# Conditioned two-layer block on eight cores: the third tile's tokens are also loaded by feature, and its statistics reach all partitions through DRAM

### What does this kernel compute?

```python
def reference(x, t, mask, ...):
    m = mask[:, :, None]
    shift, scale, gate_msa = split(silu(t) @ ada_w + ada_b, 3)
    norm = layernorm(x) * (1 + scale[:, None]) + shift[:, None]
    norm = where(m, norm, 0)
    fwd = gelu(norm @ ssm_w1 + ssm_b1) @ ssm_w2 + ssm_b2
    bwd = flip(gelu(flip(norm) @ bwd_w1 + bwd_b1) @ bwd_w2 + bwd_b2)
    x = x + gate_msa[:, None] * where(m, fwd + bwd, 0)
    shift, scale, gate = split(silu(t) @ ffada_w + ffada_b, 3)
    n = layernorm(x) * (1 + scale[:, None]) + shift[:, None]
    h = gelu_tanh(n @ ff_w1 + ff_b1)          # 512 -> 1024
    return x + gate[:, None] * (h @ ff_w2 + ff_b2)
```

### Which lines change?

The host sends the third tile a second time, by feature (`x2_by_feature`, 1 MB a core), and a DMA puts it into `xhat` once TensorE has turned the second tile out of it. The mean and `rstd` of the 512 tokens, which lie by partition, are stored to DRAM one number a token (two DMAs), and loaded back into every partition (two DMAs, 256 KB each, into `mean_all`). VectorE subtracts and multiplies by them with two instructions over 128x2048, then multiplies by the scale, four instructions over 128x512; this comes in between and behind the low parts of pipe `a`'s input, and before its hidden layer. `centre` and `turn_chunk` of the third tile are gone; the shift, the high cut and the low part of the third tile now read `xhat` instead of `ps_x`, and the copies that pipe `a` puts into `xhat` wait for the low parts. Besides this, `pick` and `spread` are made by one instruction each instead of four, and the 1 that was added to a column of biases is now added in `keep`. The branch for more than 288 masked tokens, not taken with this mask, is changed a little too.

```diff
+        mean_all = sb("mean_all", [P, 2, W])
...
+        stat_d = nc.dram_tensor("stat_rows", [2, W], F32).ap()
...
+            sp.wait_ge(b.x_turned, 2 * K)
+            sp.dma_start(xhat[:, :, :], x2_by_feature).then_inc(x2_turned_in, DMA)
             store_out(0)
             sp.wait_ge(out_stored[0], DMA)
             load_x(2)
+            sp.wait_ge(b.mean_done, 3 * J)
+            sp.wait_ge(b.rstd_ready, 6)
+            with nc.allow_non_contiguous_dma(reason="one number a token"):
+                sp.dma_start(stat_d[0:1].rearrange("o (j p) -> p (o j)", p=P), mean_var[:, :, 0]).then_inc(stat_stored, DMA)
+                sp.dma_start(stat_d[1:2].rearrange("o (j p) -> p (o j)", p=P), rstd[:, :]).then_inc(stat_stored, DMA)
+            for i in range(2):
+                sp.wait_ge(stat_stored, 2 * DMA)
+                sp.dma_start(mean_all[:, i, :], stat_d[i:i + 1].to_broadcast([P, W])).then_inc(stat_in, DMA)
             sp.wait_ge(a.x_turned, K)
...
             for k in range(K):
                 act.wait_ge(b.shifted, K * 2 + k + 1)
-                cut(y_hi[:, k, :], ps_x[k % 2][:, :]).then_inc(b.y_hi_ready, 1)
+                cut(y_hi[:, k, :], xhat[:, k, :]).then_inc(b.y_hi_ready, 1)
                 if k < M - RING - 3:
                     cut_ring(M + RING + 3 + k)
...
+            act.wait_ge(b.y_lo_ready, 3 * K)
             for f in range(K // 2):
                 cut(xhat[:, f, 0:CAP], ps_o[f][:, 0:CAP]).then_inc(so_copied, 1)
             for t in (2, 3):
@@ -606,17 +622,16 @@
...
-            def keep(i, table, bank, bias, first, end):
+            def keep(i, table, bank, bias, plus, first, end):
                 dve.wait_ge(first_done, i + 1)
                 bias = bias[:, first:end].rearrange("p (k o) -> p k o", o=1).to_broadcast([P, end - first, B])
-                nc.vector.tensor_tensor(table[:, first:end, :], bias,
-                                        bank[:, B * first:B * end].rearrange("p (k b) -> p k b", b=B), ALU.add
-                                        ).then_inc(kept, 1)
+                nc.vector.scalar_tensor_tensor(out=table[:, first:end, :], in0=bias, scalar=plus,
+                                               in1=bank[:, B * first:B * end].rearrange("p (k b) -> p k b", b=B),
+                                               op0=ALU.add, op1=ALU.add).then_inc(kept, 1)
                 dve.wait_ge(kept, i + 1)
...
-            keep(0, scaleT, ps_o[K - 1], scale_col, 0, K)
+            dve.wait_ge(columns_ready, 1)
+            keep(0, scaleT, ps_o[K - 1], scale_col, 1.0, 0, K)
...
                 if m == 2:
-                    for k in range(K):
-                        rows = slice(B * k, B * k + B)
-                        nc.vector.tensor_copy(
-                            spread[rows, :].rearrange("p (b q) -> p b q", q=PER),
-                            ident[rows, rows].rearrange("p (b o) -> p b o", o=1).to_broadcast([B, B, PER])
-                        ).then_inc(spread_ready, 1)
+                    dve.wait_ge(pick_ready, 1)
+                    nc.vector.tensor_copy(spread[:, :].rearrange("p (b q) -> p b q", q=PER),
+                                          pick[:, :].rearrange("p (b o) -> p b o", o=1).to_broadcast([P, B, PER])
+                                          ).then_inc(spread_ready, 1)
...
             dve.wait_ge(x_in[1], DMA)
             measure(b, 2, x_tile(2))
-            centre(b, 2, x_tile(2))
-            low_input(a, 0, (0, 1, 0, 1), ps_x, CAP)
+            low_input(a, 0, (0, 1, 0, 1), ps_x, CAP, (0, 1))
+            dve.wait_ge(x2_turned_in, DMA)
+            dve.wait_ge(stat_in, 2 * DMA)
+            nc.vector.tensor_tensor(xhat[:, :, :], xhat[:, :, :], mean_all[:, 0:1, :].to_broadcast([P, K, W]),
+                                    ALU.subtract).then_inc(x2_centred, 1)
+            low_input(a, 0, (0, 1, 0, 1), ps_x, CAP, (2,))
+            dve.wait_ge(x2_centred, 1)
+            nc.vector.tensor_tensor(xhat[:, :, :], xhat[:, :, :], mean_all[:, 1:2, :].to_broadcast([P, K, W]),
+                                    ALU.mult).then_inc(x2_normal, 1)
+            low_input(a, 0, (0, 1, 0, 1), ps_x, CAP, (3,))
+            dve.wait_ge(x2_normal, 1)
+            for k in range(K):
+                nc.vector.tensor_tensor(by_token(xhat[:, k, :]), by_token(xhat[:, k, :]), to_tokens(scaleT[:, k, :]),
+                                        ALU.mult).then_inc(b.scaled, 1)
...
             low_hidden(a, 0, between_a, CAP)
             for k in range(K):
-                chunk_input(b, 2, k)
-                low_input(b, 2, chunks=(k,))
+                add_shift(b, 2, k, xhat[:, k, :], shiftT[:, k, :])
+            low_input(b, 2, range(K), [xhat[:, k, :] for k in range(K)])
             dve.wait_ge(a.o_summed, 1)
+            dve.wait_ge(b.y_lo_ready, 3 * K)
             for f in range(K // 2, K):
                 nc.vector.tensor_copy(xhat[:, f, 0:CAP], ps_o[f][:, 0:CAP]).then_inc(so_copied, 1)
...
-                chunk_input(b, 3, k)
+                chunk_input(b, 3, k, 2)
...
                         low_hidden(g_, s)
+                        if r:
+                            nc.vector.tensor_tensor(tokens, tokens, table_b[:, 1:2, :].to_broadcast([P, J, D]), ALU.add
+                                                    ).then_inc(g_.biased, 1)
+                            dve.wait_ge(g_.biased, J * N + t + 1)
                         dve.wait_ge(g_.o_summed, s + 1)
                         for j in range(J):
                             if r:
                                 nc.vector.tensor_tensor(ps_o[j][:, :], ps_o[j][:, :], gate_b, ALU.mult
-                                                        ).then_inc(g_.biased, 1)
-                                dve.wait_ge(g_.biased, J * s + j + 1)
-                                nc.vector.tensor_tensor(ps_o[j][:, :], ps_o[j][:, :], gate_b2, ALU.add
...
-            pe.wait_ge(pick_ready, K)
+            pe.wait_ge(pick_ready, 1)
...
-            def turn_chunk(pipe, t, k):
+            def turn_chunk(pipe, t, k, turned):
 
                 if k == 0:
-                    pe.wait_ge(pipe.xhat_ready, J * t + J)
+                    pe.wait_ge(pipe.xhat_ready, J * turned + J)
                 if k >= 2:
                     pe.wait_ge(pipe.y_lo_ready, K * t + k - 1)
                 for j in range(J):
@@ -1108,7 +1132,7 @@
 
...
-                    pe.wait_ge(spread_ready, K)
+                    pe.wait_ge(spread_ready, 1)
...
                     nc.tensor.matmul(to, cut_hi[:, part], lo, start=False, stop=False)
                     last = nc.tensor.matmul(to, cut_lo[:, part], hi, start=False, stop=(m == M - 1))
                 last.then_inc(a.o_summed if m == M - 1 else ring_used, 1)
-                if m in TURN_AFTER:
-                    turn_chunk(b, 2, TURN_AFTER.index(m))
...
-            layer2(b, 2, lambda k: turn_chunk(b, 3, k), LATE_TURN_AFTER)
...
+    def third_by_feature(tokens):
+
+        tile = tokens.reshape(P, -1, features)[:, 8:12, :]
+        return np.ascontiguousarray(tile.transpose(2, 1, 0).reshape(features // P, P, -1).transpose(1, 0, 2))
+
...
+    for m in maps:
+        m['x2_by_feature'] = third_by_feature(m['x'])
```

More of the change, by code:

```diff
@@ L22, in build @@
 def build(nc, x, cond, mask, ada_w, ada_b, ssm_w1, ssm_b1, ssm_w2, ssm_b2, bwd_w1, bwd_b1, bwd_w2, bwd_b2,
-          ffada_w, ffada_b, ff_w1, ff_b1, ff_w2, ff_b2, out):
+          ffada_w, ffada_b, ff_w1, ff_b1, ff_w2, ff_b2, x2_by_feature, out):
     B, S, D = x.shape
@@ L152, in build @@
         so_copied, so_turned = sem("so_copied"), sem("so_turned")
+        x2_turned_in, stat_stored, stat_in = sem("x2_turned_in"), sem("stat_stored"), sem("stat_in")
+        x2_centred, x2_normal = sem("x2_centred"), sem("x2_normal")
         pick_ready, spread_ready, parts_done, parts_ready = (
@@ L473, in _ @@
             cut_w1(3)
-            act.wait_ge(columns_ready, 2)
+            act.wait_ge(columns_ready, 1)
             def cut_weights(m):
@@ L607, in to_tokens, with modulate @@
                 return table.rearrange("p (o b u) -> p o b u", o=1, u=1).to_broadcast([P, J, B, PER])
-            def modulate(pipe, t, k, bank, by):
-                dve.wait_ge(pipe.x_turned, K * t + k + 1)
+            def modulate(pipe, t, k, bank, by, turned):
+                dve.wait_ge(pipe.x_turned, K * turned + k + 1)
                 nc.vector.tensor_tensor(by_token(bank), by_token(bank), to_tokens(by), ALU.mult).then_inc(pipe.scaled, 1)
@@ L615, in add_shift, with chunk_input @@
                 nc.vector.tensor_tensor(by_token(bank), by_token(bank), to_tokens(plus), ALU.add).then_inc(pipe.shifted, 1)
-            def chunk_input(pipe, t, k, between=lambda: None):
-                modulate(pipe, t, k, ps_x[k % 2], scaleT[:, k, :])
-                between()
+            def chunk_input(pipe, t, k, turned):
+                modulate(pipe, t, k, ps_x[k % 2], scaleT[:, k, :], turned)
```

(54 more changed lines are left out.)

### What does the profiler show before the change?

How to read it: one execution, slowest core, us unless ns; L and a number is a source line. 1 busy time by engine, 2 the same in 40 slices (tenths; PEclk the granted TensorE clock), 3 DMA queues, 4 the chain that set the end, 5 groups by cost and what they waited for, 6 DMA issues and landing times.

```text
span 246.4 us, 3080 instructions; the slowest of 8 cores (245.7 to 246.5 us)
## 1 busy us (share of the span) xinstructions
PE 236.2 (96%) x1194; PEld 192.7 (78%) x1194; DVE 146.7 (60%) x260; ACT 86.1 (35%) x150; POOL 63.5 (26%) x64
## 2 busy tenths in 40 slices
PE   5998998999999999999999999999999999999992
PEld 4756786448888888877799999888888888888891
DVE  4579399658598953684038376527976692235231
ACT  3127685440011554701068833345201125440000
POOL 5115798422200040071038763060020000000000
PEclk9999999999999999999999999999999999999999
DMA  6999999399700444300400450220000004001111
GB/s 105 308 285 316 280 343 317 92 308 304 255 3 0 170 136 161 144 0 0 141 30 3 170 170 3 96 67 21 1 0 0 3 0 170 0 4 41 46 43 51
DMA packets 11844, 28.26 MB, mean 115 GB/s; under 512 B 1090, under 2 KB 2394, under 8 KB 10800
## 3 DMA queue, kind: packets, MB, share of 16 engines
q1 hardware_dynamic: 11216, 26.81, 34.0%
q0 software_dynamic: 512, 1.12, 1.8%
q10 hardware_dynamic: 96, 0.08, 0.1%
HBM read 22.69 MB, written 5.83 MB: 116 GB/s over the span
## 4 chain that ended last, share of the span: by engine, by line
PE 81%; DVE 9%; DMA 3%; ACT 3%; issue 1%; POOL 0%; SPq 0%; DVEq 0%; ACTq 0%
PE ps_o L1080 12%; PE ps_o L1082 12%; PE ps_o L1081 11%; PE ps_h L1069 9%; PE ps_h L1070 9%; PE ps_h L1074 9%; DMA x_sb<-in_x 3%; DVE h_lo L632 2%; PE ps_x L1016 2%; DVE spread L730 2%; PE ps_h L1145 2%; PE ps_o L1159 2%; PE ps_o L1160 2%; PE ps_h L1146 2%; PE ps_o L1161 2%; PE ps_h L1147 2%
## 5 line engine op out<-in xcount | busy, mean ns | idle before, releaser
L632 DVE TENSOR_TENSOR h_lo<-whole,h_hi 128x512 fp32r<-128x512 f32 (+1 forms) x40 | 31.2, 784 | 49.1 <-ACT h_hi L457 49.0
L1080 PE MATMUL ps_o<-w_hi,h_hi 128*128 128x512 f32 (+1 forms) x128 | 50.7, 396 | 0.0
L1082 PE MATMUL ps_o<-w_hi,h_lo 128*128 128x512 f32 (+1 forms) x128 | 49.1, 384 | 0.0
L1081 PE MATMUL ps_o<-w_lo,h_hi 128*128 128x512 f32 (+1 forms) x128 | 49.1, 384 | 0.0
L1069 PE MATMUL ps_h<-y_hi,w_hi 128*128 128x512 f32 x120 | 47.0, 392 | 0.9 <-ACT h_hi L457 0.8
L1070 PE MATMUL ps_h<-y_hi,w_lo 128*128 128x512 f32 x120 | 46.7, 389 | 0.0
L456 ACT ACTIVATE whole<-ps_h,columns 128x512 f32<-128x512 f32 (+1 forms) x40 | 26.1, 652 | 52.9 <-PE ps_h L1074 40.1
L1074 PE MATMUL ps_h<-y_lo,w_hi 128*128 128x512 f32 x120 | 32.1, 389 | 0.0
L435 ACT ACTIVATE y_hi<-ps_x 128x512 fp32r<-128x512 f32 (+1 forms) x16 | 8.8, 552 | 60.6 <-DVE ps_x L615 47.6
L1082 PEld LDWEIGHTS ps_o<-w_hi,h_lo 128*128 128x128 f32 x128 | 24.1, 188 | 5.0
L1080 PEld LDWEIGHTS ps_o<-w_hi,h_hi 128*128 128x128 f32 x128 | 24.1, 188 | 4.7 <-issue 0.2
(11 more groups left out here) (154 smaller groups left out, 332.2 us busy)
## 6 DMA issues: line engine op xcount, KB each, us to landing
raw<-in_L_cond_ff_w SPq DMA_DIRECT2D x3, 1024.0 KB, 17.4
x_sb<-in_x SPq DMA_DIRECT2D x3, 1024.0 KB, 6.0
out<-x_sb SPq DMA_DIRECT2D x3, 1024.0 KB, 3.9
early<-in_L_cond_ffada_w SPq DMA_DIRECT2D x4, 512.0 KB, 10.4
raw<-in_L_cond_ada_w SPq DMA_DIRECT2D x2, 1024.0 KB, 14.5
raw<-in_L_cond_ssm_w SPq DMA_DIRECT2D x2, 1024.0 KB, 13.3
raw<-in_L_cond_bwd_w SPq DMA_DIRECT2D x2, 1024.0 KB, 9.6
x_sb<-in_x SPq DMA_DIRECT2D x2, 512.0 KB, 7.7
```

Source lines behind the costliest of these rows:

```text
L632: nc.vector.tensor_tensor(h_lo[:, m, 0:width], whole[:, m % 2, 0:width], h_hi[:, m, 0:width].bitcast(F32), ALU.subtract).then_inc(pipe.h_l ...
L1080: nc.tensor.matmul(to, hi, w2_hi[:, m, part], start=(m == 0), stop=False)
L1081: nc.tensor.matmul(to, hi, w2_lo[:, m, part], start=False, stop=False)
L1082: return nc.tensor.matmul(to, lo, w2_hi[:, m, part], start=False, stop=(m == M - 1))
```

### How long did it take before?

| | |
|---|---|
| time, median of 3 runs | 250.02 us (249.84 to 251.25) |
| the profiled execution's own time | 250.0 us |
| its span, first to last instruction | 246.4 us |
| TensorE busy (PE) | 236.2 us, 96% |
| VectorE busy (DVE) | 146.7 us, 60% |
| ScalarE busy (ACT) | 86.1 us, 35% |
| GpSimd busy (POOL) | 63.5 us, 26% |
| share of TensorE in the chain that ended last | 81% (VectorE 9%, DMA 3%) |
| granted TensorE clock, mean of a core | 0.994 to 1.000 |
| eight cores' spans | 245.7 to 246.5 us |

### What happened to the run time?

The edit cost 5.9% of the run time.

The changed kernel takes 264.94 us (median of 4 runs, 264.07 to 265.66) against 250.25 us before: ratio 1.0588, 95% interval 1.0564 to 1.0612. It is 14.7 us slower.

A forecast was written before the change was run, and what follows sets the result against it. TensorE was taken to bound the kernel where the change acts. Gains of 1.5 + 0.8 + 0.1 = 2.4 us gave 247.6 us, set to 247.8 us for a possible short stall; 8 times in 10 between 246.6 and 251.0 us.

The forecast's parts named there:

- the guess of 9 to 10 us: Small-element stores of the statistics to DRAM and broadcast loads behind them, after `rstd`: 9 to 10 us, close but in time.
- The bound: Latest landing of the statistics that still feeds pipe `a`'s first layer: about 119.3 us, 11 us after `rstd`.
- strongest way to the other side: The 1,024 four-byte stores make the statistics land 5 us past the bound, at about 124 us: 252.6 us; slower by over 1%: 0.16.
- a wait of 5 us: If the statistics land late, TensorE stands still about 5 us in pipe `a`'s first layer, counted as 5 us lost.
- The turns: Third tile's four turns leave TensorE's path in pipe `a`'s second layer: about 1.9 us, 1.5 us left after the ring's slack.
- the ring's slack: Pieces of the weight ring lose as much slack as the turns took; 0.4 us allowed for it.
- the side part: `spread` falls from 5.1 to perhaps 1.3 us, TensorE's 0.8 us wait goes; dropped column addition gains 0.1 to 0.2 us.
- VectorE's new work before the first layer: Before pipe `a`'s first layer: two long instructions of 2.3 us each, four scales of some 2.6 us.
- TensorE's 0.8 us wait: TensorE's wait behind the making of `spread` on VectorE: should go, 0.8 us gained.

### Why was the prediction wrong?

1. **The main cause: 1,024 four-byte writes packed side by side in DRAM, 16 into each 64 bytes.** They carry the mean and `rstd` (the inverse root of the variance) of 512 tokens, in two stores. Their packets were through in about 1 us, but the second store counted as landed only after 12.6 to 21.3 us, depending on the core. With as many writes of four bytes, each 64 bytes from the next, both stores landed in 1.9 to 4.7 us and the kernel took 246.48 us; 512 bytes apart, 1.8 to 4.3 us and 246.13 us (one run each, with two input rows loaded instead of the statistics). With the way through DRAM taken out it took 246.66 us, against 264.94 us as changed. So 18.3 us hang on these transfers, and the closeness of the writes is what made the stores late. Not shown is how near they must be: nothing between 4 and 64 bytes was tried, and stores of 16 bytes a partition, four to each 64 bytes, landed in 1.9 to 3.9 us. Nor does a run show by what mechanism close writes are late.

2. **The step that failed** was the guess of 9 to 10 us from `rstd` to the statistics in all partitions. It took 28.1 us on the slowest core (issue at 106.7 us, arrival at 134.8 us): 21.3 us of stores and 6.0 us of loads behind them make most of it. The bound, the latest landing that holds nothing up, was put at 119.3 us. Its working was sound: the kernel being 1.4 us ahead at that point, it becomes about 118 us, and with the numbers 64 bytes apart the statistics came as late as 117.6 us on one core and TensorE did not wait. The guess was the term without a row behind it on which the whole forecast hung. The forecast also named this as its strongest way to the other side, but let the statistics come only 5 us late (252.6 us) and gave "slower" 0.16; they came 15.5 us behind its bound.

3. **A wait of TensorE costs more than its length.** The forecast took a wait of 5 us as 5 us. Of the 19.5 us that the masked tokens' first layer grew by, 15.9 us are the wait, and 3.6 us came on top. In the wait the granted clock fell from 1.00 to 0.50, and 27 matmuls behind it, most of them 0.24 us apart instead of 0.13 us, took 6.8 us instead of 3.5 us, 3.3 us more. By the Trainium skill, "TensorE: Matmul & The Clock Gate", section on what is actually happening, the gate throttles an idle array and activity releases it; the trace agrees, 0.50 after the idle stretch and 0.95 at 146 to 148 us.

4. **The turns: right in kind, the ring's slack too small.** Taking four turns out of the second layer of the masked tokens was to give 1.9 us less 0.4 us for the weight ring, 1.5 us. That stretch fell from 14.57 to 13.71 us, 0.86 us, and to 13.70 us with the transfers taken out. The turns themselves were 1.93 us, so the eight steps between them grew by 1.07 us. From the third on they start 1.70 us apart instead of 1.58 us. The trace shows why, though no run changed this alone: the third tile's shifts and low parts, for which VectorE read `ps_x` in PSUM before, now read and write SBUF alone, at 1.44 us instead of 0.7 us each, and beside them GpSimd's splits of the ring take 1.65 us instead of 1.29 us, one behind the other. The forecast put this at nothing. In time, the third tile's part without its transfers gave about 1.2 us (3.4 us with everything but the transfers, 2.2 us with the side part alone).

5. **VectorE's new work before the first layer: right.** The two long instructions took 2.29 us each, as read from another of the same size, and the four scales 2.48 us.

6. **The side part: right in kind, too small.** `spread` fell from 5.06 to 1.31 us, TensorE's 0.8 us wait behind it went, and by the masked tokens' first layer the changed kernel was 1.36 us ahead, against 0.9 us forecast. The side part alone (`pick`, `spread` and the addition of 1, in the kernel before) measured 248.27 us against 250.48 us, 2.2 us, because the time outside of the profiled span also fell, from 3.2 to 3.5 us to 2.0 us. What does that is open.

The sum, on the profiled cores: -1.36 us ahead of the masked tokens, +19.53 us in their first layer, -0.86 us in their second, +17.3 us of span; the time outside of the span fell by 1.7 us (250.0 - 246.5 = 3.5 us, 265.61 - 263.8 = 1.8 us), which leaves 15.6 us for the profiled execution and is near the 14.7 us between the medians.

**Open:** why the cores differ. The second store and the loads took 13.6 and 10.8 us on core 2, and 21.3 and 6.0 us on core 3; 12.6 and 12.6 us on core 4, 20.2 and 6.3 us on core 5; 14.1 and 11.9 us on core 6, 21.2 and 6.0 us on core 7; 16.4 and 6.4 us on core 0, 16.5 and 6.6 us on core 1. It may be that two neighbours' writes stood in one line, and the first core's loads behind the second one's writes: without stores the loads took 3.3 to 5.3 us. Cores 0 and 1 do not show it, as both were alike. The Trainium skill, "HBM Reference", in its opening lines, has the memory shared between pairs of cores. No run here had one core of a pair without stores, so this is argued and not shown.

### What carries over to other kernels?

Before numbers are sent through DRAM one by one, look at how close they fall: here four-byte numbers side by side, 16 to each 64 bytes, made 12.6 to 21.3 us of a store that takes under 5 us with the numbers 64 bytes apart. Writing 16 bytes a partition (249.16 us, with the order restored by strided reading) got back 15.8 of the 18.3 us, so the shape of the store is the first thing to change. When a new transfer feeds an engine that works in order, write down the latest time at which it may land, and if no row has the price of the transfer, let the range and the chances carry that, together with the half clock that followed the long wait of TensorE here. And when work of VectorE moves from PSUM to SBUF, look at what GpSimd does beside it: here its splits slowed, and took back about half of what the turns gave.

### What did the runs show of the hardware?

- Small writes: 1,024 of four bytes, 1 us of packets; up to 21.3 us to the receipt when they lie side by side, up to 4.7 us when they lie 64 bytes apart. 256 writes of 16 bytes side by side: up to 3.9 us.
- Reading one float32 operand with a step of 16 bytes (and one dimension more in the access pattern) made a 128x2048 operation of VectorE 3.83 us long, 2.29 us with a step of 4 bytes.
- VectorE beside GpSimd: four 128x512 multiplications in `xhat` took 2.48 us with GpSimd idle, four additions in it 5.77 us with GpSimd subtracting in SBUF, and GpSimd's own subtractions went from 1.29 to 1.65 us. The Trainium skill, "SBUF — State Buffer", section on the two separate sides, has VectorE with two SBUF inputs and a GpSimd operation that reads SBUF take one shared port pair in turn, the other one blocked for the whole instruction. The trace agrees that they hinder each other, 1.44 us against 0.62 us and 1.65 us against 1.29 us, but not that the turns are whole instructions: in 10.3 us they did six splits and seven instructions of VectorE, which at 1.29 and 0.62 us would fill 12.1 us.
